# The third layer's factored rows are stored one chunk later in SyncE's order

**Profile.** The page is one execution under the profiler, slowest core; times in us unless marked ns, Lnnn a source line. Parts: engine busy times, 40 slices in busy tenths (PEclk is TensorE's granted clock), DMA queues, the critical chain, the costliest instruction groups (busy, mean ns, idle before and its releaser), DMA issues.

```text
span 1841.9 us, 22899 instructions
## 1 busy us (share of the span) xinstructions
PE 1438.7 (78%) x6078; PEld 924.2 (50%) x6078; DVE 1419.5 (77%) x3056; ACT 1111.6 (60%) x2769; POOL 1237.0 (67%) x910
## 2 busy tenths in 40 slices
PE   4788888888886677777677767766677599999995
PEld 2555555555554566666544444443444355555553
DVE  5798999999998699999876565555665577887874
ACT  1687878787878588888854444444445434434432
POOL 7888887777788777788664444444454258888874
PEclk8788888888888799999898888888788899999998
DMA  6344444444434467676623333333333433433420
GB/s 161 96 101 109 108 106 104 109 105 112 108 94 117 103 164 184 186 186 187 177 75 93 92 92 93 110 104 107 96 82 86 131 88 93 103 92 93 107 77 21
DMA packets 165797, 205.06 MB, mean 111 GB/s; under 512 B 66825, under 2 KB 97920, under 8 KB 165668
## 3 DMA queue, kind: packets, MB, share of 16 engines
q1 hardware_dynamic: 108068, 179.45, 35.3%
q0 software_dynamic: 57600, 24.15, 7.7%
HBM read 147.12 MB, written 70.80 MB: 118 GB/s over the span
## 4 chain that ended last, share of the span: by engine, by line
PE 49%; DVE 19%; ACT 12%; issue 10%; DMA 6%; SPq 3%; POOL 0%; DVEq 0%; ACTq 0%; POOLq 0%
PE po L1369 21%; DMA rel<-in_etype 6%; PE pb L1604 6%; PE pt L1358 6%; DVE bst L755 5%; DVE run L830 3%; PE pc L1478 2%; ACT x L1067 2%; PE po L1364 2%; PE po L1429 2%; ACT so L1263 2%; DVE masked L965 2%; PE pa L1618 2%; PE pa L1645 1%; PE pb L1645 1%
## 5 line engine op out<-in xcount | busy, mean ns | idle before, releaser
L533 POOL DMA_INDIRECT xs<-target_rows,slot_all x236 | 320.6, 1359 | 290.9 <-DMA xs<-source_rows 213.9
L1067 ACT ACTIVATE x<-y,nmr,rst 125x128 f32<-125x128 f32 x800 | 322.5, 483 | 162.5 <-DVE nmr L780 161.7
L1369 PE MATMUL po<-wnt,rt 128*125 128x384 f32 x800 | 297.6, 518 | 0.0
L965 DVE SCALAR_TENSOR_TENSOR masked<-rel,st 128x500 f32<-128x500 int32 x175 | 107.0, 671 | 189.0 <-DMA rel<-in_etype 173.3
L1358 PE MATMUL pt<-ident,x 125*128 125x125 f32 x800 | 133.0, 293 | 112.4 <-issue 112.4
L1369 PEld LDWEIGHTS po<-wnt,rt 128*125 128x125 f32 x800 | 162.8, 206 | 97.3 <-issue 21.8
L1369 PE MATMUL po<-wnt,run 128*125 128x384 f32 x600 | 201.5, 486 | 0.0
L540 POOL DMA_INDIRECT out_rows<-do,last_all x100 | 146.5, 1465 | 65.4 <-issue 44.7
L1358 PEld LDWEIGHTS pt<-ident,x 125*128 125x128 f32 x800 | 102.4, 155 | 149.8 <-issue 148.8
L533 POOL DMA_INDIRECT xs<-in_x,src_all x100 | 146.0, 1460 | 34.6 <-issue 34.3
L1067 ACT ACTIVATE do<-yd,nmr,rst 125x128 f32<-125x128 f32 x400 | 163.7, 483 | 6.2 <-DVE nmr L780 6.2
(11 more groups left out here) (190 smaller groups left out, 3106.5 us busy)
## 6 DMA issues: line engine op xcount, KB each, us to landing
xin<-in_x SPq DMA_DIRECT2D x100, 224.0 KB
out_rows<-res SPq DMA_DIRECT2D x100, 224.0 KB
source_rows<-so SPq DMA_DIRECT2D x75, 224.0 KB
target_rows<-do SPq DMA_DIRECT2D x75, 224.0 KB
xs<-source_rows SPq DMA_DIRECT2D x59, 224.0 KB
same<-same_d SPq DMA_DIRECT2D x50, 250.0 KB
rel<-in_etype SPq DMA_DIRECT2D x50, 250.0 KB
xd<-target_rows SPq DMA_DIRECT2D x46, 224.0 KB
```

The costliest lines, as they stand in the source:

```text
L533: return nc.gpsimd.indirect_dma_start(out=to, out_offset=None, in_=table, in_offset=bass.IndirectOffsetOnAxis(ap=index, axis=0), bounds_ch ...
L965: V.scalar_tensor_tensor(out=masked[:, r, :], in0=rel[b][:, :], scalar=float(r), in1=st[:, :], op0=ALU.is_equal, op1=ALU.mult).then_inc(q[ ...
L1067: last = A(to[:, j, :], y[:, j, :], ACT.Identity, scale=rst[s][:, k:k + 1], bias=nmr[s][:, k:k + 1])
L1369: last = mm(po[0:R, j * 512:j * 512 + NT * D], left(j), wnt[:, k, :, :].rearrange("k t d -> k (t d)"), start=start, stop=stop, skip_group_ ...
```

**Timings so far.**

- median of 3 runs: 1840.75 us (1837.97 to 1842.14)
- the profiled execution: 1843.65 us
- its span: 1841.9 us
- PE busy: 1438.7 us, 78%
- VectorE (DVE) busy: 1419.5 us, 77%
- ScalarE (ACT) busy: 1111.6 us, 60%
- GpSimd (POOL) busy: 1237.0 us, 67%
- mean traffic: 111 GB/s
- VectorE idle before the masks, ended by the relation row: 173.3 us, 21 times

**Reference program.**

```
def _L2_gnn_ref(h, weight, src, dst, rel):
    hw = jnp.einsum('ni,rio->nro', h, weight)
    msg = hw[src, rel]
    return jax.ops.segment_sum(msg, dst, num_segments=n_nodes)
...
x = _layernorm(x + _L0_gnn_ref(x, edge_index, edge_weight, edge_attr_64, ...))
x = _layernorm(x + _L1_gnn_ref(x, src, dst, ...))
x = _layernorm(x + _L2_gnn_ref(x, L2_gnn_weight, src, dst, edge_type_8))
x = _layernorm(x + _L3_gnn_ref(x, ..., src, dst, edge_type_3, node_type_3))
```

**Modification.** In the loop, the store of the factored rows that stands near the end of step c is that of chunk c + 1, where it was that of chunk c + 2. Ahead of the loop only chunk 0 is stored, where it was 0 and 1, and the load of source rows 3 stands ahead of that store. Nothing that is computed changes.

```diff
@@ -439,9 +439,8 @@
                 load_dense(d + 4)
                 store_dense(d - 6)
             stored(1)
+            sources2(3)
             store_sources2(0)
-            sources2(3)
-            store_sources2(1)
             def sources3(c):
                 k, q = c % 3, ph[3]
                 sp.wait_ge(q["tS"], at(c - 2))
@@ -492,8 +491,8 @@
                     sources3(2)
                 if c >= 1:
                     store2(c - 1)
-                if there(c + 2):
-                    store_sources2(c + 2)
+                if there(c + 1):
+                    store_sources2(c + 1)
                 store_dense(d - 7)
             targets3(1)
             store2(EC - 1)
```

**After the run.** The edit saved 3.7% of the run time.

The changed kernel takes 1771.06 us (median of 4 runs, 1770.71 to 1773.82) where the kernel before, timed beside it, takes 1840.06 us (1837.97 to 1842.14): 69.0 us less, a ratio of 0.9628 with a 95% interval of 0.9612 to 0.9645. The profiled execution took 1771.28 us.

A forecast was written before the change was run, and what follows sets the result against it. The prediction took the third layer's closed loop through the late relation row as the bound; gains of 59, 7 and 12 us, together 78 us, led to 1760 us, with a range of 1736 to 1784 us.

The forecast's parts named there:

- The direction: Whole kernel: predicted to get faster, chance 0.93, against 0.05 for within 0.2% and 0.02 for slower.
- the wait that stays: SyncE's queue, third layer's loop: the wait for ScalarE's product isn't removed, since the source load refills a buffer the product reads.
- The gain of 3.5 us a chunk in 17 chunks, 59 us: Third layer's loop: moving store, result store and dense load ahead of the wait takes 3.5 us off each of 17 chunks.
- two prices: Three transfers between wait and relation row: 2.6 us by issue; by traffic up to 1.3 us each, 3.9 us for three.
- 2.3 us in three late chunks, 7 us: Late in the third layer's loop: three chunks that have no dense load gain 2.3 us each, 7 us.
- 6 us in each of the last two: Last two chunks: no source load is left, so the row no longer waits for the product; some 6 us each, 12 us.
- The loop: Third layer: a closed cycle of relation row, masks, scales, ScalarE's rows, TensorE's turn, product, next row.
- VectorE keeps about 5 us of idleness a chunk: VectorE in the third layer's loop: about 5 us idle stays per chunk, so nothing new should end first.
- A few us from TensorE's clock: TensorE after its own wait (granted clock 0.61): a shorter wait may lift the clock and give a few us more.
- The way to the other side: Later store and regrouped transfers meet indirect gathers; TensorE's turn waits 1 us per chunk more than the row gains: 1865 us.

**Why the prediction was right, and which of its terms was too large.**

**What made the kernel faster.** In the third layer's loop SyncE asked for the relation row, which VectorE's masks need, only after it had waited for ScalarE's newest product and had then issued a store, a result store, a dense load and a source load. The change puts the first three ahead of the wait. The row is asked for 0.89 us after the product instead of 3.44 us (means of 15 chunks), and VectorE's wait for it falls from 173.3 us to 104.1 us; the kernel falls by 69.0 us. That the row's way is the cause is shown from both sides. With nothing but the row's load moved ahead of the wait in the kernel before, it took 1664.02 us where it had taken 1840.48 us. With seven small transfers put between source load and row in the changed kernel it took 1814.62 us where it had taken 1771.06 us.

**The direction, and the wait that stays: right.** The prediction said that the source load waits for the same product, so that the wait moves and doesn't go. SyncE still waits for that product, 252.4 us in 20 waits, at the source load. The store now finds its rows made, but that is not the gain in the middle chunks; the gain is that less is issued behind the wait. With the bare wait put back at its old place in the changed kernel, and the older store ahead of it, the kernel took 1818.95 us: still 21.5 us less than before. Had the avoided wait been the gain, all of it would have gone.

**The gain of 3.5 us a chunk in 17 chunks, 59 us: too large, and this is the term that missed.** It measured 3.01 us a chunk, 51.1 us. The prediction had two prices for the three transfers. The first, 2.6 us by the time of their issues, held: 2.55 us. The second, up to 1.3 us for a transfer and 3.9 us for three by their traffic, was read from the distances of the stores where loads run out, and I chose a figure near it. But the row's time from asking to masks fell by only 0.37 us, to 4.81 us, with 672 KB less ahead of it. Put in one issue between source load and row of the changed kernel, the same 672 KB lengthened that time by 1.97 us, and the kernel took 1815.83 us. Issue time with hardly any bytes cost too: with the seven transfers of 8 KB the row was asked for 3.16 us later and the masks came 2.43 us later after the product. So the two prices overlap and do not add up. The distance of the stores was no clean price for traffic either: it held the issue of the missing load itself. In the kernel before the row was asked for 3.39 us after the product with the last dense load (1326.07) and 2.57 us after it without one (1345.92), which is 0.8 of the 1.3 us.

**2.3 us in three late chunks, 7 us: also too large,** 4.9 us, by the same prices. **6 us in each of the last two: right in sum,** 11.9 us together, since no source load is left there that waits for the product. With the wait put back, VectorE waits for the row 21 times again, where it was 19 in the changed kernel. The terms of the prediction gave 78 us; measured in the loop they are 67.9 us, less 1.3 us lost at its start.

**The loop: closed, but by a somewhat other path.** The prediction had ScalarE's rows between the scales and TensorE's turn. In the changed kernel's chain VectorE's scan (1.27 us) and TensorE's relation products (4.08 us) stand there. This changed nothing in the sum.

**VectorE keeps about 5 us of idleness a chunk: right,** 104.1 us in 19 waits, 5.5 us each. **A few us from TensorE's clock: hardly any.** The granted clock in the middle of the loop rose from 0.82 to 0.87 of 2.4 GHz in the mean, yet masks to next product took 12.96 us instead of 13.05 us. Only where the wait was wholly gone was the clock 1.00, and that way 10.88 us: with the row's load alone moved, I had expected 1712 us, and 2.2 us in each of 21 chunks make 46 of the 48 us that I missed. In the kernel before TensorE stood idle for 6.18 us up to 1226.91; its granted clock was then 0.50 (1.2 GHz) from 1226 to 1229 us and 1.00 from 1233 to 1237, and in the next round 0.50 again from 1248 to 1252 and 1.00 from 1252 to 1256. The Trainium skill (TensorE: Matmul & The Clock Gate, HAM oscillation) tells of a loop in which waits for DMA let the clock fall again in every round; the traces agree, with a mean granted clock of 0.82 beside waits of 8 us and of 1.00 without them.

**The way to the other side did not come about.** It held that the moved transfers would hold back the source rows and TensorE's turn. ScalarE's waits for that turn stayed at about 3 us (48.0 us in 16 waits in the changed kernel between 1000 and 1300 us, 37.7 us in 12 before), and GpSimd's waits for the source rows fell, from 144.8 us to 113.9 us in the same stretch.

**What to carry to other kernels.**

Where an engine's queue issues transfers in program order, ask at each wait which of the issues behind it is needed first, and what stands between. Here moving three transfers out of that stretch gave 69 us, and lifting the needed one over the wait, which it had no part in, 176 us. The Trainium skill (DMA: Bandwidth & Descriptors, Rules for kernel authors) asks for a transfer early and a wait late; with the row asked for 9.7 us ahead of its masks, against 4.7 us to land (median), VectorE's wait for it was gone.

Do not add up issue time and bytes when you price a transfer ahead of another: in these runs the larger of the two came nearer than the sum, within 0.4 us with 672 KB in six issues, and 0.7 us too high with seven small ones. Take the price from the time between product and use, not from the loop's period. And when a wait goes that lets TensorE idle in every round, count its slower clock as part of the wait.

**What the runs showed that I had not expected.**

- An issue of SyncE costs about the same for 8 KB as for 30 or 80 times that: 0.45 us (seven in 3.12 us) for 16 rows of 512 B, 0.34 us for 672 KB, 0.35 us for the broadcast row of 250 KB.
- From the kernel before to the changed one a higher clock gave hardly anything; it did when the wait was gone: waits of VectorE for the row of about 8, 5.5 and 0 us a chunk went with granted clocks of 0.82, 0.87 and 1.00, and with 13.05, 12.96 and 10.88 us from masks to next product. With longer waits than in the changed kernel, the kernel with small transfers had a shorter way (12.41 us) at a lower clock (0.83 between 982 and 1333 us). Why the way alternates between some 12.4 and 13.6 us in neighbouring chunks was not tried; in the kernel before the eight relation products took 5.43 us in one chunk and 4.68 us in the next.
